# Routing the last chunk between the first tiles of an MoE kernel, with sets of five and three chunks

## What was changed

The sets become chunks 0-4 and 5-7, with 24 and 16 units. The rings of loaded units and of results grow from 8 to 10 buffers. The padding of the second set is stored after the loads of the first 8 units, ahead of the others, and the wait for the scattered rows becomes a function of its own (`regions_filled`). The logits, top two, statistics, ranks and slots of the last chunk come behind the first transpose of the tiles and between units 0 and 1, and the second set's table in units 2 and 3. In the opening, warm-up matmuls and the handling of the experts' weights come in another order. The arithmetic is the same.

```diff
--- before.py
+++ after.py
 BATCHES = [(n, n + 1) for n in range(CHUNKS)]
-SETS = [(0, 4), (4, 8)]
+SETS = [(0, 5), (5, 8)]
 LAST = len(BATCHES) - 1
...
 WROW = 2 * 2 * H + 2 * P
-RING = 8
-YB = 8
+RING = 10
+YB = 10
 NOWHERE = 1 << 20
...
                     sp.dma_start(zs[g][bass.ds(ends_at[e], P), :], nulls[:]).then_inc(nulls_stored[g], 16)
+
+            def regions_filled(g):
                 for n in range(*SET_CHUNKS[g]):
...
             pad_regions(0)
-            load_set(0, FIRST[1])
+            regions_filled(0)
+            load_set(0, 8)
             pad_regions(1)
+            load_set(8, FIRST[1])
+            regions_filled(1)
             load_set(FIRST[1], FIRST[1] + 8)
...
             pe.wait_ge(ident_ready, 1)
-            keep_warm(12)
+            keep_warm(10)
             pe.wait_ge(rw_loaded, 16)
...
             nc.tensor.matmul(ps_h[:, 0:E], centre[:], rwT[:], start=True, stop=True).then_inc(rwT_ready, 1)
+            keep_warm(6)
             centre_weights(0)
+            transpose_x(0)
             centre_weights(1)
-            keep_warm(4)
-            transpose_x(0)
-            keep_warm(4)
             pe.wait_ge(ckw_ready, 1)
             conv(0, 0)
-            centre_weights(2)
             conv(0, 1)
             transpose_x(1)
-            centre_weights(3)
+            centre_weights(2)
             pe.wait_ge(rwc_ready, 1)
...
                     rank(0)
+                    centre_weights(3)
                 if n + 1 < CHUNKS:
...
                 conv(n, 1)
+                if EARLY + n - 1 < E:
+                    centre_weights(EARLY + n - 1)
                 if n >= 2:
                     rank(n - 1)
-                if EARLY + n - 1 < E:
-                    centre_weights(EARLY + n - 1)
                 if n == SET_CHUNKS[0][1] + 1:
                     table(0)
+            at = {}
+            pe.wait_ge(pad_even, CHUNKS - 1)
+            pe.wait_ge(pad_odd, CHUNKS - 1)
+            transpose_z(0)
             logits(CHUNKS - 1)
             transpose_t(CHUNKS - 1)
-            rank(LAST)
-
-            at = {}
-            pe.wait_ge(pad_even, CHUNKS)
-            pe.wait_ge(pad_odd, CHUNKS)
             pe.wait_ge(relu_ready, CH * CHUNKS)
-            pe.wait_ge(t_copied, 2 * CHUNKS)
             pe.wait_ge(w_hi_ready, E)
...
             pe.wait_ge(down_loaded, 16)
-            transpose_z(0)
             for u in range(UNITS + 2):
...
                     at.update(experts_of(u, min(u + 4, FIRST[SET_OF_UNIT[u]] + SLOTS[SET_OF_UNIT[u]])))
+                if u == 3:
+                    table(1)
                 if u + 1 < UNITS:
                     transpose_z(u + 1)
+                if u == 1:
+                    pe.wait_ge(t_copied, 2 * CHUNKS)
                 if u < UNITS:
                     gate_up(u, at[u])
-                if u == 1:
-                    table(1)
+                if u == 0:
+                    rank(LAST)
                 if 1 <= u <= UNITS:
...
             nc.scalar.activation(th[:], neghalf[:, 0:BT], ACT.Silu)
+            normalise_x(0)
             weight_heads(0)
-            normalise_x(0)
-            weight_heads(1)
             act.wait_ge(pads_zeroed, 2)
             pads(0)
+            weight_heads(1)
             normalise_x(1)
...
             conv_relu(0, 0)
-            weight_heads(2)
             conv_relu(0, 1)
             pads(1)
-            weight_heads(3)
+            weight_heads(2)
             copy_rows(0)
...
                 if n == 1:
+                    weight_heads(3)
                     row_scalars(0)
...
                     row_scalars(n - 1)
+            z_heads(0)
             copy_rows(CHUNKS - 1)
-            row_scalars(CHUNKS - 1)
-            z_heads(0)
             for u in range(UNITS + 2):
...
                     silu(u)
+                if u == 1:
+                    row_scalars(LAST)
                 if u >= 2:
...
                 ALU.mult).then_inc(ckw_ready, 1)
-            weight_tails(0)
             dve.wait_ge(pads_zeroed, 2)
...
             variance_x(1)
+            weight_tails(0)
             dve.wait_ge(rwT_ready, 1)
             nc.vector.tensor_copy(rwc[:], ps_h[:, 0:E]).then_inc(rwc_ready, 1)
-            weight_tails(1)
             shift_x(1)
             stats_x(2)
-            weight_tails(2)
+            weight_tails(1)
             stats_x(3)
...
             shift_x(2)
+            weight_tails(2)
             top_two(0)
...
             deviation_t(0)
-            weight_tails(3)
             slots(0)
...
             pass_on(0)
+            weight_tails(3)
             stats_x(4)
+            stats_x(5)
+            variance_x(3)
+            shift_x(3)
             for n in range(1, CHUNKS):
...
                     weight_tails(EARLY + n - 1)
-                if n <= 3:
-                    stats_x(n + 4)
-                if n in (1, 3):
-                    variance_x(n // 2 + 3)
-                    shift_x(n // 2 + 3)
+                if n in (1, 2):
+                    stats_x(n + 5)
+                if n == 3:
+                    variance_x(4)
+                    shift_x(4)
                 if n == SET_CHUNKS[0][1]:
...
                     table_row(0)
+                if n == CHUNKS - 1:
+                    z_tails(0)
                 top_two(n)
-                stats_t(n)
-                deviation_t(n)
-                scale_gap(n)
-            slots(LAST)
-            z_tails(0)
+                if n < CHUNKS - 1:
+                    stats_t(n)
+                    deviation_t(n)
+                    scale_gap(n)
             for u in range(UNITS + 2):
+                if u == 3:
+                    table_row(1)
                 if u + 1 < UNITS:
...
                 if u == 0:
+                    stats_t(CHUNKS - 1)
+                    deviation_t(LAST)
+                    scale_gap(LAST)
+                if u == 1:
+                    slots(LAST)
+                if u == 2:
                     table(1)
-                if u == 1:
-                    table_row(1)
                 if 1 <= u <= UNITS:
...
                 if 0 <= u - FIRST[1] - 4 < NT[0] // PIECE:
```

## The computation

```python
x = x + relu(conv(ln_c(x), kernel, groups=8) + bias)      # 16x16x16x128
t = x.reshape(16, 256, 128)
z = ln_t(t).reshape(-1, 128)                              # 4096 tokens
logits = z @ router_w.T                                   # 8 experts
topk_vals, topk_idx = top_k(logits, 2)
dense_w = scatter(softmax(topk_vals), topk_idx)           # [4096, 8]
g = einsum('sd,edh->esh', z, w_gate)                      # h = 256
u = einsum('sd,edh->esh', z, w_up)
y = einsum('esh,ehd->esd', silu(g) * u, w_down)
out = t + einsum('esd,se->sd', y, dense_w)
```

## The kernel as it stood

| what | value |
|---|---|
| median of 3 runs | 252.48 us |
| the profiled execution's own time | 252.54 us |
| its span in the profile | 250.8 us |
| mean granted TensorE clock | 0.917 |
| TensorE matmul busy | 201.3 us, 80% |
| VectorE busy | 156.6 us, 62% |
| GpSimd busy | 151.5 us, 60% |
| ScalarE busy | 126.1 us, 50% |
| mean DMA traffic | 116 GB/s |

### Profiler output for the unedited kernel

The page is one execution under the profiler, slowest core; times in us unless marked ns, Lnnn a source line. Parts: engine busy times, 40 slices in busy tenths (PEclk is TensorE's granted clock), DMA queues, the critical chain, the costliest instruction groups (busy, mean ns, idle before and its releaser), DMA issues.

```text
span 250.8 us, 4798 instructions
## 1 busy us (share of the span) xinstructions
PE 201.3 (80%) x1214; PEld 171.1 (68%) x1214; DVE 156.6 (62%) x628; ACT 126.1 (50%) x332; POOL 151.5 (60%) x184
## 2 busy tenths in 40 slices
PE   7997996996979536699699999589999999995000
PEld 7685784874868425588598888488887888884000
DVE  2568769989978982755355555535698666563044
ACT  2545976785677414255345665426555555563000
POOL 7342373677777777777777665626565667666400
PEclk9999999997999965799889999979999999999555
DMA  5999011111432551111334334241594333621194
GB/s 150 357 372 345 4 54 33 48 50 47 117 80 74 125 135 52 50 50 55 92 88 106 89 79 121 72 111 42 147 316 102 83 88 89 192 85 38 35 319 148
DMA packets 32922, 29.09 MB, mean 116 GB/s; under 512 B 5093, under 2 KB 26729, under 8 KB 32896
## 3 DMA queue, kind: packets, MB, share of 16 engines
q1 hardware_dynamic: 27920, 20.08, 28.5%
q0 software_dynamic: 4544, 8.50, 10.3%
q10 hardware_dynamic: 432, 0.20, 0.3%
HBM read 16.97 MB, written 12.71 MB: 118 GB/s over the span
## 4 chain that ended last, share of the span: by engine, by line
PE 35%; DVE 21%; DMA 11%; POOL 10%; issue 9%; SPq 7%; ACT 5%; POOLq 1%; DVEq 0%; ACTq 0%
PE ps_y L463 8%; POOL zs L991 7%; DMA yb<-y,zt 4%; PE ps_gu L439 4%; PE ps_h L451 4%; PE ps_gu L441 4%; PE ps_gu L440 4%; PE ps_gu L356 3%; DMA zt<-zs 3%; DMA spare<-yb 2%; ACT xn L541 2%; POOL yb L999 2%; PE ps_z L428 2%; SPq L310 2%; PE ps_y L336 2%
## 5 line engine op out<-in xcount | busy, mean ns | idle before, releaser
L999 POOL DMA_INDIRECT yb<-y,zt x78 | 76.3, 979 | 42.6 <-ACT y L613 27.3
L991 POOL DMA_INDIRECT zs<-rows,slot x64 | 62.9, 982 | 26.1 <-issue 21.8
L869 DVE SCALAR_TENSOR_TENSOR hh<-ps_gu,zt,sg 128x256 f32<-128x256 f32 x78 | 34.2, 479 | 43.6 <-ACT sg L604 43.6
L604 ACT ACTIVATE sg<-ps_gu,zt 128x256 f32<-128x256 f32 x78 | 32.9, 471 | 34.1 <-PE ps_gu L441 34.0
L356 PE MATMUL ps_gu<-pad,ckw 128*128 128x256 f32 x192 | 45.1, 384 | 0.1
L463 PE MATMUL ps_y<-wall,hT 128*128 x312 | 42.8, 282 | 0.0
L356 PEld LDWEIGHTS ps_gu<-pad,ckw 128*128 128x128 f32 x192 | 36.0, 192 | 7.9 <-issue 3.2
L463 PEld LDWEIGHTS ps_y<-wall,hT 128*128 128x128 f32 x312 | 39.5, 199 | 0.1
L439 PE MATMUL ps_gu<-wall,z_lo 128*128 x78 | 36.0, 462 | 0.0
L613 ACT ACTIVATE y<-ps_y,zt 128x128 f32<-128x128 f32 x78 | 24.4, 365 | 22.6 <-PE ps_y L463 22.6
L440 PE MATMUL ps_gu<-wall,z_hi 128*128 x78 | 32.0, 410 | 0.0
(11 more groups left out here) (125 smaller groups left out, 239.4 us busy)
## 6 DMA issues: line engine op xcount, KB each, us to landing
zt<-zs SPq DMA_DIRECT2D x78, 65.5 KB
spare<-yb SPq DMA_DIRECT2D x16, 256.0 KB, 4.3
rows<-x_rows SPq DMA_DIRECT2D x8, 256.0 KB, 6.2
spare<-gate_up_w SPq DMA_DIRECT2D x8, 256.0 KB, 6.2
xc<-x_cols SPq DMA_DIRECT2D x8, 256.0 KB, 6.3
out<-rows SPq DMA_DIRECT2D x8, 256.0 KB, 3.4
yb<-y,zt POOLq DMA_INDIRECT x78, 2.4
zs<-nulls SPq DMA_DIRECT2D x18, 65.5 KB, 3.6
```

Of the source, the lines that this page charges most:

```text
L604: last = nc.scalar.activation(sg[u % 2][:, s, :], ps_gu[u % 2][:, s * N:s * N + H], ACT.Silu, scale=zt[:, u % RING, s, RSTD:RSTD + 1])
L869: last = nc.vector.scalar_tensor_tensor(hh[u % 2][:, s, :], ps_gu[u % 2][:, s * N + H:(s + 1) * N], zt[:, u % RING, s, RSTD:RSTD + 1], sg[ ...
L991: nc.gpsimd.indirect_dma_start(zs[g], bass.IndirectOffsetOnAxis(slot[:, k, n * TT + t:n * TT + t + 1], 0), rows[:, k, n * TT + t, :], None ...
L999: nc.gpsimd.indirect_dma_start(yb, bass.IndirectOffsetOnAxis(zt[:, u % RING, s, ID:ID + 1].bitcast(U32), 0), y[u % YB][:, s, :], None, bou ...
```

## Measured

Faster: a run takes 3.9% less time than it did.

The changed kernel took 241.71 us (median of 4 runs, 241.33 to 243.47) beside 252.6 us for the kernel before (4 runs, one more than in the table above): a ratio of 0.9606, with a 95% interval of 0.9544 to 0.9667. Measured again later, the ratio was 0.9652 (0.9584 to 0.972). The profiled execution took 241.33 us, its span is 239.6 us and its mean granted clock 0.924.

The account below looks back on a forecast made before the run. GpSimd's scatters were taken to set the pace until the first combine at 116.53 us, then TensorE at 2.96 us a unit. Terms -9.7 + 4 - 1 gave about -7 us: 245.5 us, range 240 to 251 us.

Parts of the forecast that it names:

- the first wait: TensorE's 2.34 us stall at unit 8, which can't load before unit 0 is combined; ten buffers were to remove it.
- the second wait: TensorE's 3.35 us stall at unit 20, put down to the second set's late-stored padding; storing it earlier was to remove it.
- the slower matmuls behind them: Matmuls behind each of TensorE's two stalls, said to cost about 1 us more per stall; 2 us in the sum.
- The routing between the tiles: VectorE does the last chunk's routing and the table in units 0 to 3, giving back about 4 us.
- The reordered opening: The new order of work in the opening, said to gain a microsecond at most.
- The shorter last gather: Second set's last gather, 16 to 12 token columns: its 6.16 us and the additions behind it lose some 2 us.
- The first tiles: First set needs 40 scatters instead of 32, ending at about 85 us; first tiles at about 92 to 93 us.
- The other side: Routing holds up units 0 to 3 by 15 us, GpSimd runs dry before the last chunk: about 258 us; slower, chance 0.08.

## Review

### Why the prediction was right in direction and range, and wrong in one cause

The forecast was 245.5 us, in a range of 240 to 251 us; 241.71 us was measured, a ratio of 0.9606, 10 us less than before (0.9652 when it was measured again, 8.8 us).

**The main cause: TensorE's two waits for loaded tiles are gone, and ten buffers instead of eight are enough for that.** From the transpose of unit 4 to that of unit 39 (a unit is two tiles) the trace of the kernel before has 113.8 us and that of the changed kernel 105.3 us, 8.5 us less. The deeper ring alone, in the kernel before, gives 104.4 us there and took the time from 252.44 to 244.18 us, 8.2 us. The forecast had the mechanism of the first wait: GpSimd's queue holds the first store of results (116.5 us in the trace of before) behind all 64 scatters, and with eight buffers TensorE waited 2.34 us at unit 8 for one to come free. With ten it had two more units, 5.9 us of work, and the wait was gone.

The ring isn't the only way to this. The changed kernel with eight buffers still took 6.9 us less than before (0.9728), with small waits of 0.44 and 1.82 us: its first units come later, so that TensorE is only 4.9 us ahead of the first store of results at unit 4, where it was 8.3 us ahead before. So in the changed kernel the two buffers are worth 2 to 3 us, not clear of noise.

**The step that failed: the second wait was booked as a gain of its own, of the padding's new place.** The forecast took the 3.35 us ahead of the second set's first unit for a stall that the ring leaves and that goes when the padding is stored earlier. With the ring alone and the padding in its old place 0.38 us of it were left; with the padding put back in the changed kernel there was no wait at all, at a ratio of 0.9579, no slower than the changed kernel. SyncE stored the padding only behind the load of the first set's last unit, and that load waited for a buffer; with two more buffers the padding was stored at 144.35 us instead of 151.33 us. Storing it earlier may well be another cure: in the changed kernel with eight buffers there was no wait at the second set's first unit either. But beside the ring it has nothing left to gain. The number came out all the same, since the forecast's terms for both waits and the slower matmuls behind them, 2.3 + 3.4 + 2 = 7.7 us, are close to the 8.2 us of the ring alone.

**The routing between the tiles costs time, as said, and probably more than said.** The forecast was that VectorE, idle ahead of the first tiles, would do the last chunk's routing and the second set's table in units 0 to 3 with too little to spare, and give back 4 us. From unit 0 to unit 4 the two traces have 17.5 us before and 19.2 us after, 1.7 us more; but the kernel before paid for routing there too, with 4.57 us of waiting for VectorE ahead of unit 1. The better measure is the changed kernel with the routing ahead of the tiles: on one chip it was 6.7 us faster by the ratios (0.9386 and 0.9652) and 4.3 us by the medians (240.82 and 245.12 us). With sets of five and three TensorE waits for the fortieth scatter anyway (8.74 us ahead of the first tile), so most of the routing could stand in that wait, of which 3.2 to 3.5 us were left then. Between the tiles TensorE waits for VectorE (2.73 us at unit 3, 2.55 us for the table), at the lower clock. This is the windows view of the changed kernel from the first transpose to unit 4 (us, busy times of PE, PEld, DVE, ACT and POOL, granted clock, DMA share, GB/s):

```profile
89.40:108.60 19.20, 13.86 (x64) 11.46 (x64) 11.97 (x63) 6.47 (x18) 14.58 (x15) 0.70 0.42 103
```

The clock granted was 0.70 on average, a mix of 1.2 and 2.4 GHz, after 8.74 us of idle time, and a transpose of two tiles took 0.66 us instead of 0.38 us. The Trainium skill, "TensorE: Matmul & The Clock Gate", section "Loop structure matters more than you think", says that matmuls behind a long wait for a DMA run at the lower clock; this trace agrees, 8.74 us of wait and 0.66 us for the transposes behind it. But the lower clock isn't new with the change: in the kernel before, without that wait, unit 0's transposes took 0.66 us too and the clock up to unit 4 was 0.65. With the routing ahead of the tiles the clock in these units was 0.70 too, but they took 13.0 us instead of 19.2 us.

**Two terms came out larger.** The reordered opening was put at a microsecond at most; alone in the kernel before it gave 2.1 us (a ratio of 0.9915, 0.9868 to 0.9962), by a way that no trace shows, and putting the old opening back into the changed kernel (0.9637, 0.9575 to 0.9699) made no clear difference. The shorter last gather was put at 2 us; from the landing of the last rows to the end it gave 3.0 us (14.5 to 11.5 us).

**The first tiles came at 89.5 us in the profiled execution, where 92 to 93 us was forecast.** The scatters that they wait for had landed by 84.4 us. But the forecast wasn't wrong here: in the kernels that differ only by the padding's place or by eight buffers, and so have the same first phase, the first tile came at 92.9 us, and in a second trace of the changed kernel at 95.8 us.

**The other side didn't come.** GpSimd didn't run dry ahead of the last chunk: all 26.9 us of idle time between its scatters were issue. (Of the 258 us given for that side, 245.5 + 11 = 256.5 us follow from the forecast's terms; the rest has none.)

The parts, measured one by one, were 8.2 us for the ring, 2.1 us for the opening and 3.0 us at the end, less 4.3 to 6.7 us for the routing: 6.6 to 9.0 us, where 8.8 to 10 us were measured. They aren't independent, as the ring shows (8.2 us alone, 2 to 3 us beside the rest). The split into five and three sets was not run alone in the kernel before, so its share is open; with the sets of four put back into the changed kernel the ratio was 0.9538 (0.9475 to 0.9601), no slower.

### What to carry to other kernels

Before booking two waits as two gains, follow each back to what it was waiting for: here a store that stood late in a queue was late because a load ahead of it waited for a buffer, and one edit removed both waits. Work that is moved off the front of a phase has to land where its engine has slack: if the engines are waiting at the front anyway, the front is the cheapest place. And more buffers only help as far as nothing else in the same queue holds the engines up: with sets of four, 13 buffers and 13 units' loads ahead of a gather, the engines got to the gather's rows before they had landed, the lead was gone, and the kernel took 246.11 us instead of 241.18 us with ten.

### What the runs showed of the hardware that was not expected

The first phase doesn't take the same time in every execution. The changed kernel and the one with the padding put back have the same instructions up to the first tiles. This is the windows view of the changed kernel in the first phase, and below it that of the other:

```profile
28.00:60.00 32.00, 28.74 (x170) 23.57 (x169) 29.15 (x186) 24.68 (x59) 21.79 (x22) 1.00 0.14 45
```

```profile
28.00:60.00 32.00, 29.65 (x154) 24.44 (x152) 26.68 (x172) 22.04 (x52) 19.41 (x20) 0.89 0.13 41
```

In the same 32 us the granted clock was 1.00 in the one and 0.89 in the other, the instructions done were 170 and 154 on TensorE, and the last chunk's residual addition came at 82.7 and 85.4 us. In a second trace of the changed kernel itself it came at 88.3 us, and much of that was late from the start: the same warm-up matmuls took 1.58 us in the first trace and 2.91 us in the second, though the records give a granted clock of 1.00 for the first 14 us of both, and the first convolution began at 11.42 and 15.11 us. These are lines of the two timelines of TensorE:

```profile
7.59 1.58 PE L341 MATMUL ps_y<-ident 128*128 128x128 f32 x12
```

```profile
8.69 2.91 PE L341 MATMUL ps_y<-ident 128*128 128x128 f32 x12
```

So up to 5.6 us between two traces of this first phase can be the execution's or the chip's (no run tells these two apart), and what an edit of it is worth is only told by many timed executions.

A queue's order costs through its issues too. The ten gather transfers of the first set in the changed kernel took SyncE 5.74 us to issue, and the next unit's load, issued behind them and behind a read of the table, started at 187.2 us:

```profile
179.47 5.74 SPq L312 DMA_DIRECT2D spare<-yb  x10
187.21 4.72 SPq L295 DMA_DIRECT2D zt<-zs  x8
```

TensorE, late by then, waited 0.17 us; with the units some microseconds earlier, as when the routing stands ahead of the tiles, the same order cost 2.04 us. The Trainium skill, "Trainium Kernel Development and Optimization", section "Key Constraints", says that issuing from several engines at once saves only the sequencer's issue time; here that time is 5.74 us on one queue, and no run here moved these issues to another engine.
